# Graph kernel on one core: row totals by half, plain loads by quadrant and chunk, strips of four blocks loaded by SyncE

**Trace summary.** How to read it: one execution, slowest core, us unless ns; L and a number is a source line. 1 busy time by engine, 2 the same in 40 slices (tenths; PEclk the granted TensorE clock), 3 DMA queues, 4 the chain that set the end, 5 groups by cost and what they waited for, 6 DMA issues and landing times.

```text
span 2597.3 us, 29224 instructions
## 1 busy us (share of the span) xinstructions
PE 2195.6 (85%) x11792; PEld 1693.0 (65%) x11792; DVE 1676.3 (65%) x1242; ACT 675.7 (26%) x1639; POOL 1343.5 (52%) x1440
## 2 busy tenths in 40 slices
PE   1888899999999769888899957898988999877776
PEld 1655667778888657677677745676766777644454
DVE  7676787758776246465566436666556877657666
ACT  3434341534322325011112425411111222000000
POOL 5566655555654344445454244444665665655551
PEclk9999999999999889988898969898989999987888
DMA  9999999999998677657687766888987999988885
GB/s 278 328 343 330 337 337 334 320 314 343 333 331 275 159 215 238 252 196 243 221 273 254 222 167 201 255 267 266 288 244 266 309 328 325 295 258 268 238 218 151
DMA packets 225097, 702.62 MB, mean 271 GB/s; under 512 B 48835, under 2 KB 79555, under 8 KB 224963
## 3 DMA queue, kind: packets, MB, share of 16 engines
q0 software_dynamic: 168192, 664.89, 77.8%
q1 hardware_dynamic: 51776, 34.64, 5.3%
q10 hardware_dynamic: 4994, 1.25, 0.4%
HBM read 698.55 MB, written 2.10 MB: 270 GB/s over the span
## 4 chain that ended last, share of the span: by engine, by line
PE 42%; DVE 7%; another core or an unknown queue 7%; issue 7%; SPq 2%; ACT 1%; DMA 0%; POOL 0%; DVEq 0%; ACTq 0%
PE ps_pair L795 31%; PE ps_single L807 6%; DVE ring L684 5%; PE ps_pair L800 3%; SPq L423 2%; PE ps_out L756 1%; PE ps_out L762 1%; ACT ring L502 1%; PE ps_out L751 0%; DMA ring<-in_adj_dram,index 0%; PE ps_out L758 0%; POOL ring L453 0%; PE ps_out L761 0%; ACT sum_p L521 0%
## 5 line engine op out<-in xcount | busy, mean ns | idle before, releaser
L453 POOL DMA_INDIRECT ring<-in_adj_dram,index x1424 | 1341.5, 942 | 1201.0 <-issue 390.5
L684 DVE STREAM_TRANSPOSE ring<-ring 128x2048 f32<-128x2048 f32 (+7 forms) x742 | 1498.2, 2063 | 580.7 <-ACT ring L502 353.0
L795 PE MATMUL ps_pair<-ring,vec 128*128 128x256 f32 x5760 | 1327.8, 389 | 86.0 <-issue 67.2
L795 PEld LDWEIGHTS ps_pair<-ring,vec 128*128 128x128 f32 x5760 | 1109.4, 195 | 294.3 <-issue 133.3
L807 PE MATMUL ps_single<-ring,vec 128*64 128x256 f32 x4528 | 628.7, 408 | 186.0 <-issue 165.7
L502 ACT ACTIVATE ring<-ring 128x1024 f32<-128x1024 f32 (+7 forms) x736 | 576.7, 787 | 451.9 <-DMA ring<-in_adj_dram,index 337.3
L807 PEld LDWEIGHTS ps_single<-ring,vec 128*64 128x64 f32 x4528 | 383.3, 146 | 404.2 <-issue 300.6
L519 ACT ACTIVATE sum_s<-ps_single 128x512 f32<-128x512 f32 x56 | 33.3, 594 | 547.8 <-PE ps_single L807 313.9
L521 ACT ACTIVATE sum_p<-ps_pair 128x512 f32<-128x512 f32 x45 | 26.7, 594 | 473.5 <-PE ps_pair L795 391.0
L502 ACT ACTIVATION_READ_ACCUMULATOR ring<-ring 128x1 f32 x736 | 138.9, 189 | 2.1 <-issue 2.1
L800 PE MATMUL ps_pair<-ring,vec 128*64 128x256 f32 x336 | 88.4, 405 | 35.5 <-DVE vec L634 25.9
(11 more groups left out here) (83 smaller groups left out, 442.4 us busy)
## 6 DMA issues: line engine op xcount, KB each, us to landing
ring<-in_adj_dram,index POOLq DMA_INDIRECT x1424
ring<-in_adj_dram SPq DMA_DIRECT2D x160, 96.0 KB
ring<-in_adj_dram SPq DMA_DIRECT2D x160, 64.0 KB
ring<-in_adj_dram SPq DMA_DIRECT2D x160, 32.0 KB
out_dram<-vec SPq DMA_DIRECT2D x64, 32.0 KB
res<-in_x_dram SPq DMA_DIRECT2D x4, 256.0 KB, 8.1
res<-in_x_dram ACTq DMA_DIRECT2D x4, 256.0 KB, 9.4
tmp<-in_L_gnn_weight_dram ACTq DMA_DIRECT2D x2, 64.0 KB
```

What stands on the lines that cost most here:

```text
L453: pool.indirect_dma_start(strip_of(i)[:, g, :], None, adj_q, bass.IndirectOffsetOnAxis(ap=index[:, 0:1], axis=0), element_offset=(QN * (g ...
L684: nc.vector.transpose(blocks, blocks).then_inc(s_turned, 1)
L795: last = nc.tensor.matmul(ps_pair[n % 2][:, cells], vec[:, CB * J + c, :, :], moving, start=(pair == 0), stop=(pair == pairs - 1))
```

**Old kernel.**

| what | value |
|---|---|
| time, median of 3 runs | 2600.36 us (2599.3 to 2612.91) |
| the profiled execution's own time | 2599.41 us |
| its span | 2597.3 us |
| TensorE matmul busy | 2195.6 us (85%) |
| VectorE busy | 1676.3 us (65%) |
| ScalarE busy | 675.7 us (26%) |
| GpSimd busy | 1343.5 us (52%) |
| GpSimd's DMA queue | 664.89 MB, 77.8% of 16 engines' span |
| SyncE's and ScalarE's plain DMA queue | 34.64 MB, 5.3% |

**Reference program.**

```python
def _L0_gnn_ref(x, L, weight):            # K = 4
    terms = [x, L @ x]
    for _ in range(2, K):
        terms.append(2.0 * (L @ terms[-1]) - terms[-2])
    return jnp.einsum('kni,kio->no', jnp.stack(terms, axis=0), weight)

def _L1_gnn_ref(X, adj, W, b):
    deg = jnp.clip(jnp.sum(adj, axis=1, keepdims=True) + 1.0, 1.0, None)
    h_neigh = (adj @ X + X) / deg
    out = jax.nn.relu(jnp.concatenate([X, h_neigh], axis=1) @ W + b)
    return out / jnp.maximum(jnp.linalg.norm(out, axis=1, keepdims=True), 1e-12)

h = jnp.maximum(_layernorm(x), 0.0); x = x + _L0_gnn_ref(h, adj, L0_gnn_weight)
h = jnp.maximum(_layernorm(x), 0.0); x = x + _L1_gnn_ref(h, adj, L1_gnn_W, L1_gnn_b)
```

**Modification.** Row totals: in the first sweep the half of the columns that holds the diagonal is summed, not the other one; the other half is summed in sweep two for the upper eight rows and in sweep three for the lower eight. The narrow loads go by quadrant and chunk: eight DMAs, each of twice the bytes. Strips of four blocks count as narrow, so SyncE loads them and they are turned in one step, not four. The program's cost model takes 8 us, not 9, for a narrow load.

```diff
-NARROW = 3
+NARROW = 4
-NARROW_LOAD, LANDING, COMBINE, SLACK, AHEAD = 9.0, 2.0, 4.0, 1.0, 6.0
+NARROW_LOAD, LANDING, COMBINE, SLACK, AHEAD = 8.0, 2.0, 4.0, 1.0, 6.0
...
     def summed(self, k):

         _, J0, w = self.pieces[k]
-        own = NB // 2 * (self.C // (NB // 2))
+        half = NB // 2
+        lo, hi = J0, J0 + w
         if self.sweep == 1:
-            return None if J0 <= self.C < J0 + w else (J0, J0 + w)
-        if self.sweep == 2:
-            lo, hi = max(J0, self.C + 1), min(J0 + w, own + NB // 2)
-        elif self.sweep == 3:
-            lo, hi = max(J0, own), J0 + w
+            return (lo, hi) if lo <= self.C < hi else None
+        if self.sweep == 2 and self.C < half:
+            lo = max(lo, half)
+        elif self.sweep == 3 and self.C >= half:
+            hi = min(hi, half)
         else:
             return None
         return (lo, hi) if lo < hi else None
...
-    adj_v = adj.rearrange("(a c r) m -> a r c m", a=Q, r=32)
+    adj_g = adj.rearrange("(a c r) m -> r c a m", a=Q, r=32)
...
-        more_sums = sb("more_sums", [P, SUMS, G])
+        more_sums = sb("more_sums", [P, SUMS, 2, G])
...
             if narrow[i]:
                 k = narrow_strips.index(i)
-                return s_narrow[k % NSEM], 16 * Q * Q * (k // NSEM + 1)
+                return s_narrow[k % NSEM], 16 * Q * (CB // H) * (k // NSEM + 1)
...
                 at = CB * rows[n].C + CB // H * h
-                for ar in range(Q):
+                for c in range(CB // H):
                     for a in (0, 2, 1, 3):
                         col = a * QN + J0 * UC
-                        sp.dma_start(strip_of(i)[32 * a:32 * a + 32, ar:GH:Q, :],
-                                     adj_v[ar, :, at:at + CB // H, col:col + w * UC])\
+                        sp.dma_start(strip_of(i)[32 * a:32 * a + 32, Q * c:Q * c + Q, :],
+                                     adj_g[:, at + c, :, col:col + w * UC])\
                             .then_inc(s_narrow[narrow_strips.index(i) % NSEM], 16)
...
-                    into = row_sums[:, row.C, :] if row.sweep == 1 else more_sums[:, extra_rows.index(n) % SUMS, :]
+                    into = row_sums[:, row.C, :] if row.sweep == 1 else \
+                        more_sums[:, extra_rows.index(n) % SUMS, sums_of(n).index(i) // H, :]
...
-                    nc.vector.tensor_tensor(row_sums[:, C, :], row_sums[:, C, :], more_sums[:, extra_rows.index(n) % SUMS, :],
+                    more = more_sums[:, extra_rows.index(n) % SUMS, :, :]
+                    if len(sums_of(n)) > H:
+                        then(nc.vector.tensor_tensor(more[:, 0, :], more[:, 0, :], more[:, 1, :], ALU.add))
+                    nc.vector.tensor_tensor(row_sums[:, C, :], row_sums[:, C, :], more[:, 0, :],
                                             ALU.add).then_inc(s_degsum, 1)
```

**Predicted.** The prediction saw no single bound: transfers fill the queues in the first sweep, and TensorE stands idle at short chained rows later. Its sum was 2600 - 18 - 14 = 2568 us, with 2515 to 2615 us in 8 of 10 cases.

**Effect.** The edit saved 4.7% of the run time.

The changed kernel takes 2485.22 us (median, 2479.3 to 2487.85) where the kernel before, run beside it, takes 2601.11 us: a ratio of 0.9528, interval 0.9508 to 0.9549. (The two medians alone would give 0.9554. The kernel before, run again beside each group of later runs, took 2598.0 to 2612.11 us at the median, so a run is compared by its ratio to the kernel before beside it, and some 10 us between runs of different groups tell nothing.) The forecast was 2568 us, 2515 to 2615 us: the right way, but the gain is over three times as large.

The account below looks back on a forecast made before the run.

Parts of the forecast that it names:

- the first sweep, where the transfers fill the queues: Wide first sweep: transfers fill the queues there, and the change acts mostly elsewhere; no gain was counted for it.
- the second, third and last sweep, where TensorE stood idle: Short chained rows at the starts of sweeps two and three and in the last: TensorE busy 114.33 of 150 us from 850.
- the price of the strips of four: Last sweep: moving 18 strips off GpSimd gives about 5% of 280 us, some 14 us; elsewhere in sweeps two and three nothing.
- The 175 us of GpSimd's time: GpSimd's issue: 144 of 1424 indirect loads leave, at 1.22 us each, 175 us of issue.
- The 18 us for sums and narrow loads: Short rows near the start of sweeps two and three, and SyncE's narrow loads: 15 to 20 us back, counted as 18.
- the 74 us: ScalarE's summing: 92 summed strips become 82, so about 74 of 715.6 us goes, most of it off the path.
- the view that gave 72.2 us: Waits for SyncE's narrow loads before the change: nine times, 72.2 us in all, mostly by ScalarE's sums.
- The way to end slower: SyncE's in-order queue: 18 strips of four 3 us late each give 2636 us; chance 0.20 of slower by over 0.5%.

**Why the prediction was too small.**

The main cause is that the strips of four blocks left GpSimd's indirect loads for SyncE's plain ones, so that GpSimd issues 144 indirect loads fewer. With that move alone the kernel took 0.9543 (0.9508 to 0.9579) of the time before, with the whole change 0.9528 (0.9508 to 0.9549), and with all of the change but that move 0.9983 (0.9962 to 1.0005).

Most of it comes from what GpSimd no longer issues. With the strips' data left with SyncE and 144 tiny indirect loads put back on GpSimd the kernel took 2563.3 us, 0.9858 (0.9825 to 0.989): 78 of the 116 us gained were gone. Some 28 us of them are GpSimd's time: with fills as long as those loads, and no loads, the kernel took 2513.46 us, 0.9649 (0.9613 to 0.9686). The other 50 us are what the indirect loads do beyond taking GpSimd's time.

What they do is seen in the traces: while GpSimd issues such loads without a pause, TensorE's semaphore signals come late, measured from the end of the instruction that sends them, so the end of a row of the matrix comes late and the next row waits. In one case of the kernel before the signal came 25.9 us late, and TensorE stood idle for 24.43 us. From 880 us on such lateness sums to 566 us in the kernel before, 387 us with the change, 388 us with the fills, and 547 us with the tiny loads; VectorE's waits for late row ends are 171.4, 56.9, 64.4 and 189.3 us. These go together with the issuing in all four; that they cost the 50 us is argued from this and not shown by itself.

Point by point:

- That the first sweep, where the transfers fill the queues, gives nothing held: 878 us in both. That the gain lies in the second, third and last sweep, where TensorE stood idle, held: 27, 45 and 48 us, of which 76 us are idle time of TensorE. The other 44 us, which the prediction did not have, are matmuls that took less time at a higher granted clock (0.95, 0.94 and 0.87 in the three sweeps, in place of 0.91, 0.91 and 0.83).
- The step that failed is the price of the strips of four: "about 5% of 280 us, so some 14 us", because the DMA engines were near 0.88 busy in the last sweep, and nothing in the second and third sweeps. Alone they brought 0.9543, and of that 20 and 50 us in the second and third sweeps (617 to 597 and 741 to 691) and 53 us in the last (361 to 308). The DMA share was no ceiling: in the last sweep it was 0.81 over the whole, not 0.88, and rose to 0.93 with the change. The strips of four are few in the second and third sweeps' own rows, but over half of the 144 loads were issued before the last sweep's stretch. The prediction priced an issue by GpSimd's time and by bytes, and did not ask what it does to another engine.
- The 175 us of GpSimd's time that go were rightly worked out, and are a smaller part: put back as fills, they cost 28 us (2485.22 to 2513.46). The Trainium skill (Perfetto Trace Analysis, DMA Optimizations) says that spreading DMAs over the engines that can issue them may help where the making of descriptors is the limit; here those 28 us agree, and the 50 us beyond them are not of that kind.
- The 18 us for sums and narrow loads were too much: the new row totals alone gave 0.996 (0.9942 to 0.9979), about 10 us, most of it in the second sweep; with the loads by quadrant and chunk and the 8 us of the model beside them 0.9983, which cannot be told from nothing. ScalarE's summing fell from 715.6 to 687.7 us (562.4 + 125.3), 28 us and not the 74 us that were worked out from the number of strips: the same elements are summed in fewer, larger instructions. The waits for SyncE's strips did not go. By the view that gave 72.2 us, VectorE waits 140.8 us for them in the changed kernel, the strips of four among them; those that ended as a strip landed went from 50.2 to 64.6 us.
- The way to end slower, strips of four that stand behind others on SyncE and land late, was priced at 54 us and is seen in those 64.6 us of waits; it did not decide.

What stays open: with the tiny loads put back and none of their landings awaited the kernel still keeps 1.4%. This goes as well, to 0.9986 (0.9959 to 1.0013), when GpSimd also waits 73 us for their landings; so whether that rest is the second queue's was not settled. The late signals are shown beside GpSimd's issuing, and fall and return with it; the path inside the chip by which one delays the other was not shown, and as the profile models where matmuls end, a matmul that really ended late would look the same. One run speaks against a simple price: in the kernel before with pauses put between GpSimd's loads, the late signals and the late row ends fell as far as with the change (326 and 55.8 us), but GpSimd spent 234 us more, TensorE waited 122.1 us for transposed strips in place of 34.5, and the time stayed at 1.0008 (0.9981 to 1.0034). That run does not tell what late signals cost.

**What to carry to other kernels.**

In a one-core profile a large share of "remote" or "another core or an unknown queue" (waits whose ending no instruction or DMA explains) is a finding and not a remainder: compare the time of the awaited signal with the end of the instruction that sends it, and see what GpSimd does between. Do not take the sum of such waits for a price: here it fell by 114.5 us with the change, and by as much with pauses that gained nothing. Before two pages' chains are compared, see that their shares sum to the whole span. Where GpSimd issues many small indirect loads back to back beside a chain of short rows, plain loads from another queue are worth trying even though the bytes stay and the DMA engines look nearly full: here that gained 4.6%. Put a suspected cost back in two ways, once as the thing itself and once as its time alone; only the difference between the two told issuing from being busy.

**What the runs showed of the hardware.**

Signals of one engine can be late by up to 25.9 us while those of the others are not: in the kernel before, with the DMA engines over 0.8 busy, TensorE's were 0.12 us late on average when GpSimd was not issuing indirect loads as they fell due (88 signals), 2.59 us when it had issued for 5 to 15 us without a pause (199), and 11.18 us beyond that (11 only); ScalarE's and VectorE's were 0.01 us at the median in the same run.

TensorE's instructions, too, came slowly in some such stretches. Its timeline in the kernel before, while GpSimd issued from 2292.95 to 2324.76 with one break of 2.43 us:

```profile
2302.21 0.27 PE L761 MATMUL ps_out<-rhs_x,vec_t 65*128 65x128 f32 x1
2302.91 0.37 PE L761 MATMUL ps_out<-rhs_x,vec_t 65*128 65x128 f32 x1 [0.44 <-issue]
2303.64 0.32 PE L762 MATMUL ps_out<-wb,sum_s 128*128 128x64 f32 x1 [0.35 <-issue]
2305.03 0.22 PE L762 MATMUL ps_out<-wb,sum_s 128*128 128x64 f32 x1 [1.07 <-issue]
2305.73 0.37 PE L761 MATMUL ps_out<-rhs_x,vec_t 65*128 65x128 f32 x1 [0.48 <-issue]
```

The starts lie 0.70 to 0.73 us apart, or twice that, with nothing that they wait for; the sixteen matmuls of this combination took from 2302.21 to 2315.80, 13.6 us, where those of another one in this kernel, from 896.53 to 900.31, took 3.8 us. That one, too, fell into unbroken issuing (from 881.23 to 920.92), so the issuing alone does not set the beat. ScalarE showed it there a little later: its instructions started at 903.79, 904.49, 905.88, 907.29 and 908.68, 0.70 us apart or about twice that. What sets the beat is not shown.

Smaller packets did not cost what their own times say. With the strips of four alone on SyncE, 18432 packets of 2048 bytes took 118 ns each on average, in place of 9216 packets of 4096 bytes; on GpSimd's queue packets of that size took 197 ns on average over the kernel before. By these means the same data would cost the DMA engines some 20% more (18432 x 118 against 9216 x 197). But other packets took less time, GpSimd's of 4096 bytes 191 ns on average, and the kernel took 0.9543 of the time before.
